# Turning the first rows on TensorE, moving three products behind the first scores, and writing TensorE's order out as a string

### Which function is being tuned?

```python
xn = _layernorm(x)
q = einsum('bse,oe->bso', xn, wq) + bq
qh = q.reshape(16, b, s, 16)                  # queries = keys = values
attn = softmax(einsum('hbqd,hbkd->hbqk', qh, qh) / 16)
s = einsum('bse,oe->bso', (attn @ qh).reshape(b, s, 256), wu) + bu
h = _layernorm(xn) * gamma + beta
z = silu(h @ dequant(fc1) + b1) @ dequant(fc2) + b2
out = x + s * silu(xn + 0.5 * z)
```

### What does the change do?

The first 128 rows of x, which were loaded a second time in turned form by a DMA of their own, are now turned by TensorE from the rows (two transposes) and copied out of PSUM by ScalarE; the turned x of all four groups comes in one DMA later, issued by ScalarE behind that copy. The products of groups 1 to 3 with wq go from before the turning of the first keys to behind the scores of halves 2 and 3, where warming matmuls stood; ScalarE's copy of two of them is gone, and VectorE centres them right from PSUM. ScalarE instead of VectorE saves the first turned keys, and GpSimd spreads the low part of the later keys, which VectorE did. The 20 steps of `rest_norm` that stood behind the unit ("keys", 1) are split: 13 stand behind it, 7 behind ("keys", 2). The units' order has ("turn_q", 0) ahead of ("turn_h", 0). TensorE's order is a string (S is a half's scores, P the weighing of a chunk, X a side unit), with up to six halves scored ahead of the first weighing, weighings that follow one another, and side units up to chunk 58. The declarations of semaphores are left out of the diff.

```diff
@@ -34,8 +34,8 @@
 K_ROWS = 4 * HD
 COPIES = P // K_ROWS
 LATER = GROUPS - 1
-WARM = (8, 7, 18)
-REST_STEPS = (9, 20)
+WARM = (6, 5, 18)
+REST_STEPS = (9, 13, 7)
 RING = 6
 SCORE_SLOTS = 3
 CHUNKS = GROUPS * CH
@@ -45,19 +45,43 @@
 
 FC1_UNITS = [("fc1", f, k) for f in range(FC) for k in range(EH)]
 FC2_UNITS = [("fc2", h, f) for h in range(EH) for f in range(FC)]
-UNITS = [("keys", 1), ("keys", 2), ("turn_h", 0), ("turn_h", 1), ("turn_q", 0), ("turn_q", 1), ("keys", 3)]\
+UNITS = [("keys", 1), ("keys", 2), ("turn_q", 0), ("turn_h", 0), ("turn_h", 1), ("turn_q", 1), ("keys", 3)]\
     + FC1_UNITS[:3] + [("tops",)] + FC1_UNITS[3:] + [("turn_x", 0), ("turn_x", 1)] + FC2_UNITS
-EARLIEST = {("keys", 1): 1, ("keys", 2): 3, ("turn_h", 0): 5, ("tops",): 13}
 SIDE = len(UNITS)
 INDEX = {unit: n for n, unit in enumerate(UNITS)}
 PROJECT_FROM = 4
+RAW_BEHIND = {2: (1, 2), 3: (3,)}
+
+
+PE_ORDER = (
+    "SSSSSSPXSSPSSXPSSPSSPXSPSSPXSSSXPXSPSSSXPPSSSXPSSXPXSSSXPXPSSXSSXP"
+    "SSPPSSXSPSSPSXPSSSXPSSPSSXPSSXPSSXPSSXPXSSPSSXPXSSSXPSSXPXSSP"
+    "SSPPSXSSPSSXPSSXPPSSXSSPSSXPSSXPSSSXPSSXPXSSPSSPXSSPSSXPSSXP"
+    "SSPSSPXSSPSSPPSSXSSPSSXPSSPSSXPSSXPSSXPSSPSSPSSPPP"
+)
 
 
 def pe_order():
 
-    steps = [(range(0, 2), False, range(0), False)]
-    for t in range(CHUNKS):
-        steps.append((range(min(2 * t + 2, HALVES), min(2 * t + 4, HALVES)), True, range(t, t + 1), False))
+
+    steps, half, t, at = [], 0, 0, 0
+
+    def run_of(what):
+        nonlocal at
+        first = at
+        while PE_ORDER[at:at + 1] == what:
+            at += 1
+        return at - first
+
+    while at < len(PE_ORDER):
+        halves, before, chunks = run_of("S"), PE_ORDER[at] == "X", 0
+        at += before
+        chunks = run_of("P")
+        behind = bool(chunks) and PE_ORDER[at:at + 1] == "X"
+        at += behind
+        steps.append((range(half, half + halves), before, range(t, t + chunks), behind))
+        half, t = half + halves, t + chunks
+    assert half == HALVES and t == CHUNKS
     return steps
 
 
@@ -75,7 +99,7 @@
             if projected < g and c >= PROJECT_FROM:
                 places[i, behind_chunks] = ("project", projected), weighed - 1, halves.stop - 1
                 projected += 1
-            elif unit < SIDE and weighed >= EARLIEST.get(UNITS[unit], 0):
+            elif unit < SIDE:
                 places[i, behind_chunks] = UNITS[unit], weighed - 1, halves.stop - 1
                 unit += 1
     assert unit == SIDE and projected == GROUPS - 1
@@ -186,6 +210,7 @@
 
 
         minus_ones = attn[:, 0, :]
+        x0_T = res[:, 0, :, :]
         minus_w_sum = acc_T[:, 0:EMB]
         minus_w_sum_by_place = attn_T[:, :, :].rearrange("p h n -> p (h n)")
         bq_bc = acc_T[:, EMB:2 * EMB]
@@ -332,6 +357,7 @@
         query_bank = [bank[4], bank[5]]
         key_bank = [bank[2], acc_ps[1], acc_ps[1], acc_ps[1]]
         raw_ps = [bank[0][:, 0:EMB], acc_ps[0][:, 0:EMB], acc_ps[0][:, EMB:2 * EMB], acc_ps[1][:, 0:EMB]]
+        x0_ps = bank[5][:, 0:EH * P]
         w_sum_ps, bq_ps, top0_ps = bank[1][:, 0:EMB], bank[3][:, EMB:2 * EMB], bank[3][:, 0:P]
         FIRST_KEYS, REST_KEYS = slice(0, 4), slice(4, CH)
 
@@ -349,6 +375,7 @@
         def _(sp):
             sp.dma_start(x_in[:, 0, :], x_rows[:, 0, :]).then_inc(x_loaded[0], 16)
             sp.dma_start(wq_sb[:, :, :], wq_t).then_inc(wq_loaded, 16)
+            sp.dma_start(bq_sb[:, :], bq_row).then_inc(bq_loaded, 16)
             sp.dma_start(x_in[:, 1:GROUPS, :], x_rows[:, 1:GROUPS, :]).then_inc(x_loaded[1], 16)
             sp.wait_ge(x_loaded[1], 16)
             sp.dma_start(bq_bc, bq_rows).then_inc(bq_rows_loaded, 16)
@@ -435,8 +462,10 @@
                 pool.tensor_scalar(spread_queries(0, half), q0_hi[:, half * CH // 2:(half + 1) * CH // 2, :].bitcast(F32).unsqueeze(2)
                                    .to_broadcast([P, CH // 2, 2, HD]), 1.0, 0.0, ALU.mult, ALU.add).then_inc(query_hi_spread, 1)
             pool.wait_ge(own_diag_ready, 1)
-            pool.tensor_scalar(spread_keys(0, REST_KEYS), row_part(0, REST_KEYS), 1.0, 0.0, ALU.mult, ALU.add)\
-                .then_inc(key_hi_spread[1], 1)
+            pool.wait_ge(q0_lo_ready, 1)
+            for part, spread in enumerate((key_hi_spread, key_lo_spread)):
+                pool.tensor_scalar(spread_keys(part, REST_KEYS), row_part(part, REST_KEYS), 1.0, 0.0, ALU.mult, ALU.add)\
+                    .then_inc(spread[1], 1)
             round_weights(0)
 
             for g in range(1, GROUPS):
@@ -498,13 +527,11 @@
 
         @block.scalar
         def _(act):
-            act.dma_start(xT[:, 0, :, :].rearrange("p h n -> p (h n)"), x_cols[:, 0, :]).then_inc(x0_cols_loaded, 16)
-            act.dma_start(bq_sb[:, :], bq_row).then_inc(bq_loaded, 16)
             act.wait_ge(ones_ready, 1)
             act.activation(warm_exp[:, :], ones[:, 0:1], ACT.Exp)
-            act.wait_ge(wq_loaded, 16)
-            act.dma_start(xT[:, 1:GROUPS, :, :].rearrange("p g h n -> p g (h n)"), x_cols[:, 1:GROUPS, :]).then_inc(x_cols_loaded, 16)
-
+            act.wait_ge(x0_turned, 1)
+            act.activation(x0_T[:, :, :], x0_ps.rearrange("p (h n) -> p h n", h=EH), ACT.Copy).then_inc(x0_T_ready, 1)
+            act.dma_start(xT[:, :, :, :].rearrange("p g h n -> p g (h n)"), x_cols).then_inc(x_cols_loaded, 16)
             act.wait_ge(w_sum_in_psum, 1)
             act.activation(minus_w_sum_by_place.rearrange("p (c h d) -> p c h d", h=EH, d=HD),
                            w_sum_ps.rearrange("p (h d c) -> p c h d", h=EH, d=HD), ACT.Copy).then_inc(w_sum_by_place, 1)
@@ -518,8 +545,8 @@
             for half in range(2):
                 act.activation(spread_queries(1, half), q0_lo[:, half * CH // 2:(half + 1) * CH // 2, :].bitcast(F32).unsqueeze(2)
                                .to_broadcast([P, CH // 2, 2, HD]), ACT.Copy).then_inc(query_lo_spread, 1)
-            act.wait_ge(raw_in_psum, 3)
-            act.activation(q_rows[:, 1:3, :].rearrange("p g e -> p (g e)"), acc_ps[0], ACT.Copy).then_inc(raw_saved, 1)
+            act.wait_ge(key_bank_turned, 1)
+            act.activation(keys[:, 0, FIRST_KEYS, :].rearrange("p c n -> p (c n)"), key_bank[0], ACT.Copy).then_inc(keys0_ready, 1)
             for i in range(2):
                 act.wait_ge(query_bank_turned, i + 1)
                 act.activation(queries[:, 0, i * 4:(i + 1) * 4, :].rearrange("p c n -> p (c n)"), query_bank[i], ACT.Copy)\
@@ -637,27 +664,18 @@
             def rest_norm():
                 step = ln_step[1]
                 dve.wait_ge(x_loaded[1], 16)
-                dve.bn_stats(stats[:, 3, :], x_in[:, 3, :]).then_inc(step, 1)
-                yield
-                dve.wait_ge(step, 1)
-                dve.bn_aggr(ln_mv[:, 3, :], stats[:, 3, :]).then_inc(step, 1)
-                yield
-                dve.wait_ge(step, 2)
-                dve.wait_ge(w_sum_saved, 1)
-                dve.wait_ge(raw_in_psum, GROUPS)
-                centre(3, raw_ps[3])
-                yield
-                for g in range(1, 3):
+                for g in range(1, GROUPS):
                     dve.bn_stats(stats[:, g, :], x_in[:, g, :]).then_inc(step, 1)
                     yield
-                for g in range(1, 3):
-                    dve.wait_ge(step, 2 + g)
+                for g in range(1, GROUPS):
+                    dve.wait_ge(step, g)
                     dve.bn_aggr(ln_mv[:, g, :], stats[:, g, :]).then_inc(step, 1)
                     yield
-                dve.wait_ge(raw_saved, 1)
-                for g in range(1, 3):
-                    dve.wait_ge(step, 4 + g)
-                    centre(g, q_rows[:, g, :])
+                dve.wait_ge(w_sum_saved, 1)
+                for g in range(1, GROUPS):
+                    dve.wait_ge(step, LATER + g)
+                    dve.wait_ge(raw_in_psum, max(g + 1, 3))
+                    centre(g, raw_ps[g])
                     yield
                 dve.tensor_scalar(ln_half[:, 1:GROUPS], ln_mv[:, 1:GROUPS, 1], EPS, -0.5, ALU.add, ALU.mult).then_inc(step, 1)
                 yield
@@ -722,11 +740,8 @@
             lengths(0)
             dve.wait_ge(ident_ready, 2)
             own_tops(0, 1)
-            dve.wait_ge(key_bank_turned, 1)
-            dve.tensor_copy(keys[:, 0, FIRST_KEYS, :].rearrange("p c n -> p (c n)"), key_bank[0]).then_inc(keys0_ready, 1)
             dve.wait_ge(tops_in_psum, 1)
             head_shifts(0, 1, top0_ps)
-            dve.tensor_copy(spread_keys(1, REST_KEYS), row_part(1, REST_KEYS)).then_inc(key_lo_spread[1], 1)
             for _ in range(REST_STEPS[0]):
                 next(rest)
 
@@ -917,6 +932,9 @@
                 if unit == ("keys", 1):
                     for _ in range(REST_STEPS[1]):
                         next(rest)
+                if unit == ("keys", 2):
+                    for _ in range(REST_STEPS[2]):
+                        next(rest)
                     halve_scales()
                 if unit in FC1_UNITS:
```

(29 more changed lines are left out.)

### Where does the old version spend its time?

How to read it: one execution, slowest core, us unless ns; L and a number is a source line. 1 busy time by engine, 2 the same in 40 slices (tenths; PEclk the granted TensorE clock), 3 DMA queues, 4 the chain that set the end, 5 groups by cost and what they waited for, 6 DMA issues and landing times.

```text
span 173.0 us, 3290 instructions; the slowest of 8 cores (170.4 to 173.0 us)
## 1 busy us (share of the span) xinstructions
PE 156.9 (91%) x1003; PEld 62.4 (36%) x1003; DVE 80.1 (46%) x178; ACT 143.2 (83%) x149; POOL 39.6 (23%) x53
## 2 busy tenths in 40 slices
PE   6788994998999999999999899999998998888790
PEld 6576331333233224332333225332323342222380
DVE  0567478247545953344446641335666336200141
ACT  3149898299899999899999998999999999999400
POOL 4040517480002133144431031000100004850000
PEclk9999999699999999999999999999999999999999
DMA  4759500005999999994000000000000000020001
GB/s 104 196 116 273 199 4 2 0 22 125 107 115 114 113 115 115 112 124 44 0 0 6 0 0 0 4 0 0 2 4 0 0 0 0 4 74 19 6 6 38
DMA packets 9464, 9.34 MB, mean 54 GB/s; under 512 B 1121, under 2 KB 8674, under 8 KB 9186
## 3 DMA queue, kind: packets, MB, share of 16 engines
q1 hardware_dynamic: 9152, 8.55, 34.8%
q10 hardware_dynamic: 290, 0.53, 1.0%
HBM read 3.83 MB, written 0.52 MB: 25 GB/s over the span
## 4 chain that ended last, share of the span: by engine, by line
PE 67%; ACT 9%; issue 9%; DVE 7%; DMA 4%; DVEq 0%; SPq 0%; ACTq 0%
PE accs L1176 27%; PE scores L1136 17%; ACT ring L546 8%; PE accs L1128 6%; PE accs L1118 6%; DMA wq_sb<-wq_t 3%; PE scores L1013 2%; PE accs L1192 2%; DMA xT<-x_cols 2%; PE accs L1105 2%; PE accs L1034 2%; DVE hn L681 2%; DVE keys L739 1%; PE accs L1013 1%; ACT queries L525 1%
## 5 line engine op out<-in xcount | busy, mean ns | idle before, releaser
L546 ACT ACTIVATE ring<-scores,shift 128x1024 f32<-128x1024 f32 x128 | 133.6, 1124 | 9.9 <-PE scores L1136 8.8
L1176 PE MATMUL accs<-ring,values 128*32 128x512 f32 x512 | 69.1, 611 | 5.0 <-ACT ring L546 4.9
L1136 PE MATMUL scores<-queries,keys 64*128 64x512 f32 x256 | 47.2, 445 | 0.5 <-ACT queries L525 0.5
L1136 PEld LDWEIGHTS scores<-queries,keys 64*128 64x128 f32 x256 | 19.6, 185 | 53.9 <-issue 53.8
L1176 PEld LDWEIGHTS accs<-ring,values 128*32 128x32 f32 x512 | 10.5, 108 | 26.8 <-issue 26.4
L809 DVE SCALAR_TENSOR_TENSOR u<-accs,s_quarter,u 128x512 f32<-128x512 f32 x14 | 10.5, 752 | 18.7 <-PE accs L1128 18.7
L460 POOL TENSOR_SCALAR y_hi<-y_sb 128x512 fp32r<-128x512 f32 x8 | 5.0, 622 | 48.8 <-DVE y_sb L798 48.8
L789 DVE SCALAR_TENSOR_TENSOR y_pre<-accs,cols,y_pre 128x512 f32<-128x512 f32 x8 | 6.0, 751 | 11.2 <-PE accs L1118 11.2
L831 DVE STREAM_TRANSPOSE acc_T<-accs 128x256 f32<-128x256 f32 x8 | 3.1, 428 | 16.3 <-PE accs L1176 16.3
L462 POOL TENSOR_TENSOR y_lo<-y_sb,y_hi 128x512 fp32r<-128x512 f32 x8 | 10.3, 1283 | 1.2
L785 DVE TENSOR_SCALAR y_pre<-accs,cols 128x512 f32<-128x512 f32 x8 | 6.5, 811 | 8.5 <-PE accs L1118 8.5
(11 more groups left out here) (120 smaller groups left out, 122.5 us busy)
## 6 DMA issues: line engine op xcount, KB each, us to landing
w_int<-fc_q SPq DMA_DIRECT2D x2, 1024.0 KB, 9.6
keys<-q_hi SPq DMA_DIRECT2D x12, 128.0 KB, 7.5
keys<-q_lo SPq DMA_DIRECT2D x12, 128.0 KB, 9.8
queries<-q_hi SPq DMA_DIRECT2D x12, 64.0 KB, 7.9
queries<-q_lo SPq DMA_DIRECT2D x12, 64.0 KB, 9.9
out_cols<-res SPq DMA_DIRECT2D x4, 128.0 KB, 1.8
x_in<-x_rows SPq DMA_DIRECT2D x1, 384.0 KB, 6.1
xT<-x_cols ACTq DMA_DIRECT2D x1, 384.0 KB, 3.2
```

The costliest lines, as they stand in the source:

```text
L546: act.activation(ring[:, n % RING, :], score_ps[n % SCORE_SLOTS], ACT.Exp, bias=0.0 if again else shift[:, g:g + 1], scale=SCALE).then_inc ...
L1136: mm = pe.matmul(target[:, b * QT:(b + 1) * QT], keys[half, g, c, :], queries[half, g, 4 * h:4 * h + 4, :].rearrange("p c n -> p (c n)"), ...
L1176: mm = pe.matmul(acc_ps[g % 2][q * VW:(q + 1) * VW, :], values[:, g, c, :], ring[:, (2 * t + q // 2) % RING, q % 2 * QT:(q % 2 + 1) * QT], ...
```

### How long did it take before?

| what | value |
|---|---|
| median of 3 runs | 175.28 us (174.87 to 176.17) |
| the profiled execution's own time | 174.55 us |
| its span on the slowest core (core 3) | 173.0 us |
| spans of the eight cores | 170.4 to 173.0 us |
| granted TensorE clock of the cores | 0.990 to 1.000 |
| TensorE busy | 156.9 us, 91% |
| ScalarE busy | 143.2 us, 83% |
| VectorE busy | 80.1 us, 46% |
| GpSimd busy | 39.6 us, 23% |
| exponentials, 128 of 128 x 1024 | 133.6 us busy, 1124 ns mean of one, 9.9 us idle before them |
| window 25 to 30 us | TensorE busy 2.40, ScalarE 4.62, clock 0.95 |
| window 30 to 35 us | TensorE busy 5.00, ScalarE 1.60, clock 0.71 |

### Did it help?

The kernel now needs 1.5% less time.

| | before | after |
|---|---|---|
| median time | 175.33 us (174.87 to 176.17, 4 runs) | 172.83 us (172.54 to 173.15, 4 runs) |
| ratio of after to before | | 0.9845, 95% interval 0.9805 to 0.9886 |
| spans of the eight cores in the profiled run | 170.4 to 173.0 us | 169.2 to 171.1 us |
| TensorE clock of the cores | 0.990 to 1.000 | 0.972 to 0.995 |

What follows compares the result with a forecast made beforehand. From the first exponential on, ScalarE with its 128 exponentials was taken to bound the kernel. Gains of 1.3 + 3.8 + 1.2 (1.6 less 0.4) = 6.3 us gave 169.0 us, range 166.5 to 171.8 us.

Steps and rivals of the forecast that it cites:

- the tail: Behind ScalarE's last exponential, which ends at 162.1 us: 10.9 us that the change was to leave alone.
- an earlier first exponential: At the start, with the products moved and ScalarE saving the first keys: first exponential 1.3 us earlier than 14.60 us.
- the wait near 30 us: ScalarE starves 3.78 us while TensorE awaits VectorE's save of the second turned keys; with 13 steps ahead, 3.8 us gained.
- products between the first scores: Behind ScalarE's first exponential: the products between the first scores were to cost 0.4 us of the gain.
- The spread of the units: ScalarE's waits, 0.20 us per pair where chunks have feed-forward units, and smaller ones: some 5 us, 1.6 us gained.
- The way to the other side: Products behind the first scores and later q_rows make TensorE wait for VectorE at about 25 us; clock falls; 176 us.

### Why was the prediction wrong?

**What was gained, and by what.** The 2.5 us come from the wait of ScalarE near 30 us. TensorE could not go on until VectorE had saved the second turned keys, behind 20 steps of the later groups' normalisation. The change lets VectorE save them after 13, and it gives TensorE scores and weighings to do before it asks for the next unit. With the 20 steps put back in the changed kernel it took 176.8 us and with the old order of pieces put back 175.5 us, where the kernel before took 175.8 us beside them: either loses all of the gain. With the split alone on the kernel before it took 174.6 us. That is 1.2 us less by the medians and 1.9 us by the ratio, because VectorE's remaining steps hold up the next unit in the same way (TensorE waits 1.71 us).

**Where the forecast went.** The forecast was 6.3 us. From the slowest core of the profiled execution before (core 3, which lost its clock near 30 us) to the slowest one after (core 4, which lost it near 12 us) the span shrank by 1.9 us, and by 1.8 us on core 0, whose clock held in both up to the tail:

| term of the forecast | forecast | core 3 to core 4 | core 0 to core 0 |
|---|---|---|---|
| an earlier first exponential | 1.3 us | 0.7 us | 0.1 us |
| the wait near 30 us | 3.8 us | 3.1 us | 1.7 us |
| products between the first scores | -0.4 us | -2.5 us | -0.4 us |
| the rest up to the last exponential | 1.6 us | 1.0 us | 1.0 us |
| the tail | 0 | -0.4 us | -0.6 us |
| sum | 6.3 us | 1.9 us | 1.8 us |

**The step that failed most: 0.4 us for moving the later groups' products behind the first scores.** That counted what they cost in their new place, and it was right at a full clock: waits of 0.35 and 0.38 us stand there, where the kernel before had one of 0.31 us. It left out what they had done in their old place. Without them TensorE is idle for 2.23 us before the first keys. On three of eight cores of the profiled execution the clock then fell to 0.50 (from 12 to 18.6 us on the slowest), and ScalarE waited 2.1 to 2.45 us for the scores of its fourth exponential instead of 0.35 us. Since the kernel's time is that of its slowest core, three cores are enough. With eight matmuls of no use in the gap no core fell, and the time was 171.4 us, 1.4 us less by the medians and 1.9 us by the ratios. So this part of the shortfall is shown by a run. The page "TensorE: Matmul & The Clock Gate" of the Trainium skill, section "What's actually happening", says that the clock has two levels, is set by how busy the engine was recently, and changes at a point that varies from run to run. The traces agree: the same 2.23 us of idleness stood on all eight cores, and three fell to 0.50. It was not any three. These had begun the product that gives the sums of the weights at 5.5 to 6.0 us, and the five that kept their clock at 6.5 to 6.7 us.

**The wait near 30 us, 3.8 us: right in mechanism, too large in size.** I read 3.78 us on the slowest core and took it all as gone. That core and one other had lost their clock there; on the six that kept it the wait was 2.35 to 2.38 us, and the other 1.4 us was what the halved clock cost. Of either, some 0.65 us stays, as TensorE still waits 0.49 us for the save that now stands behind the last 7 steps. In the changed kernel the split is worth much of what I had forecast, 4.0 us by the medians and 3.7 us by the ratios, the time lost when the 20 steps are put back. I had also read the save of the keys as done at 28.91 us; that is where it begins, and it ends at 29.59 us.

**The start, 1.3 us: cancelled on most cores.** I gave no working for this size. From the first write of q_hi, the high part of the projected rows, to the first exponential the median over the cores went from 5.6 to 4.5 us, 1.1 of the 1.3 us. But q_hi itself was written later, at a median of 9.3 instead of 8.5 us, and the first exponential began at 13.9 instead of 14.0 us. I had argued that turning x on TensorE gains little; it costs. The product that gives the sums of the weights, the next link of the path, now stands behind two transposes and five warming matmuls: it began at 5.5 to 6.7 us, median 6.5, against 4.9 to 6.2 us, median 5.4. That this delay is theirs is read from the timeline, where TensorE has no idle time before that product. With the five taken out, the product began at a median of 5.4 us again, but ran at half pace on five of eight cores, and q_hi was written at a median of 9.0 us, hardly earlier. So the five alone don't explain the late q_hi, and which part of the new start does stays open. The forecast was also read from core 3 alone, where wq had landed late (6.07 us).

**The spread of the units, 1.6 us: the wrong reason, and 1.0 us of it came.** I had expected it to take away the waits of 0.20 us per pair of exponentials. Nearly all of these went, but others of 0.3 to 1.2 us came: on core 0, outside the wait near 30 us and the first 25 us, the waits grew from 4.6 to 5.1 us. The gain is elsewhere. There are fewer breaks, and in longer runs the exponentials overlap, so that their own busy time fell from 133.7 to 132.0 us. With the old order put back the time rose by more, 2.6 us by the medians and 2.3 us by the ratios, mostly in the first 35 us, where ScalarE waits 1.38 us with the new order and 3.58 us with the old one (core 0 of each). Of this 1.4 us is a wait that the kernel before did not have, as its products stood elsewhere.

**The tail, taken as unchanged: 0.8 us longer.** From the last exponential to the end of the span the median over the cores went from 10.8 to 11.6 us. Side units up to chunk 58 of 64 put the gate's last pieces beside the last chunks, so that three results and their stores fall into the tail. Core 0 after, VectorE:

```profile
164.43 0.61 DVE L884 SCALAR_TENSOR_TENSOR hT<-scores,cols,hn 128x128 f32<-128x128 f32 x2 [2.09 <-DMA out_cols<-res]
```

Before, this instruction waited for TensorE's last products and began 0.94 us after the first of them had begun; now it waits for an earlier store out of the buffer that is filled next, and begins 1.57 us after the first of them had begun at 162.86 us. With the old order the tail was back at a median of 10.8 us.

**The way to the other side** that I named was that the moved products and later rows of q make TensorE wait for VectorE again at about 25 us, with a fall of the clock. This did not come about in the changed kernel. A wait of that kind, for another reason, came with the split alone on the kernel before, which does not move the products: 3.1 to 3.2 us of waiting on the three cores whose clock fell.

### What carries over to other kernels?

Before work is moved off a path, ask what the engine does in its old place: here the idle time that it left on TensorE was paid for behind it, in the clock of three cores, and one slow core is enough. The cores that start early can be the ones that pay. Size a stall on several cores, above all on one that kept its clock, and keep the clock's part of it as a term of its own. Where one engine waits for another's save, plan the earlier save together with an order that asks later for the next one: here the earlier save alone moved most of the wait to the next unit, and the new order without it left the wait where it was.

### What did the runs show of the hardware?

A gap of 2.23 us on TensorE, behind some 7 us of nearly unbroken work, was followed by a clock of 0.50 for 6.6 us on core 4; three cores in eight fell behind it, the three that had reached the gap first, and none behind a gap of 0.25 us, though four had reached it as early. Smaller gaps were followed by a fall too: with the products back in their old place TensorE was busy 3.8 of 5.5 us on core 1, with waits of 0.22 to 0.51 us between the scores, and the clock fell on six of eight cores. The busy share does not show any of it (6.38 of 6.6 us at 0.50, 6.15 of 6.6 us at 1.00). And the first matmuls of the kernel don't show in the clock's row: with the five warming matmuls behind the transposes taken out the product that gives the sums of the weights took 2.04 us on core 0, where it began at 5.0 us, and with them 1.03 us, where it began at 6.5 us, while the row stood at 1.00 in both.
